# Adjacency blocks fetched two at a time in 2 KB pieces, and one more 16 KB place for loads

### What does this kernel compute?

```python
def reference(x, adj, h, W, b):            # N, F = 8192, 128, all float32
    y = 0.9 * (adj @ x) + 0.1 * h
    x = layernorm(x + y)                   # over the 128 features, eps 1e-5
    A_hat = adj + eye(N)
    d = A_hat.sum(axis=1) ** -0.5
    A_norm = d[:, None] * A_hat * d[None, :]
    return layernorm(x + (A_norm @ x) @ W.T + b)
```

### Which lines change?

Eight row blocks of the first pass (0 to 7) and the second pass fetch two neighbouring groups at once where they can: a fetch is then 4 MB in eight DMAs into two adjoining places, and each contiguous piece is 2 KB. To keep the pieces whole, the columns of a pair of groups are dealt out so that a quadrant of partitions takes 512 neighbouring columns, and, to match, a row block is made of two runs of 256 rows that lie 512 rows apart. Everything that is indexed by rows (h, x, the output) is read and written in two runs; a fetch of one group is eight DMAs of 256 KB in 1 KB pieces. The order of the groups in row blocks 0 to 7 is set by a table, and the order in the last one changes as well. Direct steps in the first pass are kept only in row blocks 0 to 3 (ten before).

```diff
+PAIRS = {0: (0, 1, 2, 3), 1: (0, 1, 2, 3), 2: (1, 2, 3, 0), 3: (1, 2, 3, 0),
+         4: (1, 2, 3, 0), 5: (1, 2, 0, 3), 6: (2, 0, 3, 1), 7: (2, 0, 3, 1)}
...
+        if row in PAIRS:
+            for pair in PAIRS[row]:
+                two = [Load(job, group, True, group < known) for group in (2 * pair, 2 * pair + 1)]
+                if loads and row + pair > 0:
+                    fetch(*two)
+                else:
+                    fetch(two[0])
+                    fetch(two[1])
+            continue
...
+        both = iter(range(known) if row < rows - 1 else (1, 2, 3, 4, 0, 5, 6))
...
+        mine = left[job.row]
+        if len(mine) % 2 == 1:
+            fetch(Load(job, mine[0], False, True))
+        for at in range(len(mine) % 2, len(mine), 2):
+            fetch(*[Load(job, group, False, True) for group in mine[at:at + 2]])
...
-    SLOTS = 3
+    PLACES = 4
...
-    DIRECT_ROWS = 10
+    DIRECT_ROWS = 4
...
-    EARLY, LATE = SLOTS, SLOTS + 1
-    EARLY_LOADS, LATE_LOADS = 9 * GROUPS, BLOCKS * GROUPS - 1
+    EARLY, LATE, ALL_PLACES = PLACES, PLACES + 2, PLACES + 4
+    EARLY_GROUP, LATE_GROUP = 3, 1
...
+        early = LOADS[f.first].job.kind == "first" and LOADS[f.first].row < 2 * EARLY_GROUP + 2
+        usable = [*range(PLACES), *range(EARLY, LATE * early), *range(LATE, ALL_PLACES * (f.first > LAST_X))]
+        if f.count == 2:
+            usable = [place for place in usable if place % 2 == 0]
+        taken = [range(place, place + f.count) for place in usable]
+        users, f.place = min((max(last_user[place] for place in places), places[0]) for places in taken)
...
-    adj_d = adj.rearrange("(n b c) m -> n c b m", b=RB, c=Q)
+    RUNS = 2
+    RUN_BLOCKS = RB // RUNS
+    adj_d = adj.rearrange("(s q e b c) m -> s e q c b m", q=QN, e=2, b=RUN_BLOCKS, c=Q)
...
-        def load_quadrants(eng, k, quadrants):
-            load = LOADS[k]
+        def load_quadrants(eng, f, quadrants):
+
+            group, row = LOADS[f.first].group, LOADS[f.first].row
+            width = f.count * QCOLS
             for q in quadrants:
-                col = load.group * GCOLS + q * QCOLS
-                eng.dma_start(slot_view(k)[q * Q:(q + 1) * Q, :, :],
-                              adj_d[load.row, :, :, col:col + QCOLS]).then_inc(loaded[slot_of[k]], 16)
-
+                col = group // 2 * 2 * GCOLS + q * 2 * QCOLS + group % 2 * QCOLS
+                for i, run in enumerate(runs_of(adj_d, row)):
+                    eng.dma_start(view_of(f)[q * Q:(q + 1) * Q, i * RUN_BLOCKS:(i + 1) * RUN_BLOCKS, :],
+                                  run[:, :, col:col + width]).then_inc(loaded[f.place], 16)
...
             def turn(s):
-                k = s // SPL
-                if s % SPL == 0:
-                    dve.wait_ge(loaded[slot_of[k]], 16 * QN * (use_no[k] + 1))
+                f = fetch_of[s // SPL]
+                if s == SPL * f.first:
+                    dve.wait_ge(loaded[f.place], LANDED * (f.use + 1))
...
-    nc = _bacc.Bacc("TRN2", target_bir_lowering=False, num_devices=1)
+    nc = _bacc.Bacc("TRN2", target_bir_lowering=False, num_devices=1, dynamic_dma_scratch_size=512)
```

More of the change, by code:

```diff
@@ L4, with __init__ @@
 from itertools import accumulate
+class Job:
+    def __init__(self, kind, number, row):
+        self.kind, self.number, self.row = kind, number, row
+        self.begin = self.end = self.first_u = None
 class Load:
-    def __init__(self, row, group, with_x, with_u):
-        self.row, self.group = row, group
+    def __init__(self, job, group, with_x, with_u):
+        self.job, self.row, self.group = job, job.row, group
         self.with_x, self.with_u = with_x, with_u
[L17 to L25, removed]
@@ L28, in plan, with __init__, fetch @@
-def plan(rows, groups, steps_a_load):
-    loads, first, second = [], [], []
+class Fetch:
+    def __init__(self, first, count):
+        self.first, self.count = first, count
+        self.place = self.users = self.use = self.issue_at = None
+PAIRS = {0: (0, 1, 2, 3), 1: (0, 1, 2, 3), 2: (1, 2, 3, 0), 3: (1, 2, 3, 0),
+         4: (1, 2, 3, 0), 5: (1, 2, 0, 3), 6: (2, 0, 3, 1), 7: (2, 0, 3, 1)}
+def plan(rows, groups, steps_a_load):
+    loads, first, second, fetches = [], [], [], []
+    left = {row: list(range(row // 2, groups)) for row in range(rows)}
+    def fetch(*some):
+        fetches.append(Fetch(len(loads), len(some)))
+        for load in some:
+            at = len(loads) * steps_a_load
+            job = load.job
+            job.begin = at if job.begin is None else job.begin
+            job.first_u = at if job.first_u is None and load.with_u else job.first_u
+            job.end = at + steps_a_load - 1
+            loads.append(load)
@@ L30, in plan @@
     for row in range(rows):
         known = row // 2
+        job = Job("first", row, row)
+        first.append(job)
+        if row in PAIRS:
[7 more added lines that the diff above has]
+            continue
         late = {-(-(i + 1) * groups // known) - 1: i for i in range(known)}
@@ L33, in plan @@
         alone = iter(range(known, groups))
-        mine = [Load(row, late[at] if at in late else next(alone), True, at in late) for at in range(groups)]
-        first.append(Job(row, mine, len(loads), steps_a_load))
-        loads += mine
+        both = iter(range(known) if row < rows - 1 else (1, 2, 3, 4, 0, 5, 6))
+        for at in range(groups):
+            fetch(Load(job, next(both) if at in late else next(alone), True, at in late))
     for i in range(rows):
-        row = i // 2 if i % 2 == 0 else rows - 1 - i // 2
@@ L39, in plan @@
[L39 to L42, removed]
+        job = Job("second", i, i // 2 if i % 2 == 0 else rows - 1 - i // 2)
+        second.append(job)
+        mine = left[job.row]
[3 more added lines that the diff above has]
+            fetch(*[Load(job, group, False, True) for group in mine[at:at + 2]])
@@ L45, in graph_resnorm_kernel @@
+    return loads, first, second, fetches
 def graph_resnorm_kernel(nc, x, adj, h, W, b, out):
@@ L73, in graph_resnorm_kernel @@
     HQ = P // 2
-    LOADS, FIRST, SECOND = plan(BLOCKS, GROUPS, SPL)
+    LOADS, FIRST, SECOND, FETCHES = plan(BLOCKS, GROUPS, SPL)
     STEPS = len(LOADS) * SPL
@@ L78, in graph_resnorm_kernel @@
     SLOT0, SLOT1 = -10, STEPS + 28
-    DIRECT_ROWS = 10
+    DIRECT_ROWS = 4
     def direct(s):
         load = LOADS[s // SPL]
-        return s % SPL == 0 and not (load.with_x and load.with_u) and (load.row < DIRECT_ROWS or not load.with_x)
+        alone = load.job.kind == "second" or load.with_x and not load.with_u and load.row < DIRECT_ROWS
+        return s % SPL == 0 and alone
     SPLIT = [s for s in range(STEPS) if not direct(s)]
@@ L129, in graph_resnorm_kernel @@
-    LAST_EARLY = max(k for k in range(len(LOADS)) if slot_of[k] == EARLY)
+    EARLY, LATE, ALL_PLACES = PLACES, PLACES + 2, PLACES + 4
+    EARLY_GROUP, LATE_GROUP = 3, 1
+    LAST_X = max(k for k, load in enumerate(LOADS) if load.with_x and LATE_GROUP <= load.group < LATE_GROUP + 4)
+    LATE_FREE = SPL * LAST_X + SPL
+    last_user = {place: -1 for place in range(LATE)}
+    last_user.update({place: LAST_X for place in range(LATE, ALL_PLACES)})
+    uses = [0] * ALL_PLACES
+    for n, f in enumerate(FETCHES):
+        early = LOADS[f.first].job.kind == "first" and LOADS[f.first].row < 2 * EARLY_GROUP + 2
[4 more added lines that the diff above has]
+        users, f.place = min((max(last_user[place] for place in places), places[0]) for places in taken)
+        mine = range(f.place, f.place + f.count)
+        f.users = sorted({last_user[place] for place in mine} - {-1})
+        f.use = uses[f.place]
+        uses[f.place] += 1
+        f.issue_at = max([SPL * users + SPL - 1 if users >= 0 else -1] + [before.issue_at for before in FETCHES[:n][-1:]])
+        for place in mine:
+            last_user[place] = f.first + f.count - 1
@@ L132, in graph_resnorm_kernel @@
+    fetch_of = [f for f in FETCHES for _ in range(f.count)]
+    LAST_EARLY = max(k for k, f in enumerate(fetch_of) if EARLY <= f.place < LATE)
+    FETCHED_FIRST = 3
     TAKE, BACK, MIX_IN, ROOT, STATS, DEVIATION, INVERT, SCALES, SCALED, NORMAL = 1, 2, 3, 4, 4, 5, 6, 7, 8, 9
@@ L146, in second_at, with runs_of @@
         return [j for j, job in enumerate(SECOND) if job.end + offset == t]
-    adj_d = adj.rearrange("(n b c) m -> n c b m", b=RB, c=Q)
[L149 to L152, removed]
+    RUNS = 2
+    RUN_BLOCKS = RB // RUNS
+    adj_d = adj.rearrange("(s q e b c) m -> s e q c b m", q=QN, e=2, b=RUN_BLOCKS, c=Q)
+    x_v = x.rearrange("(s q e r p) f -> s e q p r f", q=QN, e=2, r=R // RUNS, p=P)
+    h_v = h.rearrange("(s q e r p) f -> s e q p r f", q=QN, e=2, r=R // RUNS, p=P)
+    out_v = out.rearrange("(s q e r p) f -> s e q p r f", q=QN, e=2, r=R // RUNS, p=P)
+    x_d = x.rearrange("(s q e t a) f -> s e q a t f", q=QN, e=2, t=TILES, a=Q)
+    def runs_of(view, row):
```

(102 more changed lines are left out.)

5 lines of the change are left out of this document (3 added, 2 removed).

### Where does the old version spend its time?

One profiled execution on the slowest core, in us unless ns is written; L12 is line 12 of the kernel. 1 busy time (PEld: TensorE's weight loads), 2 busy tenths in 40 slices (PEclk: granted clock), 3 DMA queues, 4 the chain that ended last, 5 costly groups with the idle time before them and its releaser, 6 DMA issues.

```text
span 1674.3 us, 19279 instructions
## 1 busy us (share of the span) xinstructions
PE 1550.0 (93%) x6361; PEld 1146.8 (68%) x6361; DVE 1217.4 (73%) x1393; ACT 836.9 (50%) x1007; POOL 1269.0 (76%) x659
## 2 busy tenths in 40 slices
PE   1798999999999999999999999999998898897887
PEld 1465776777777777888888888887655565565554
DVE  3887787777676676676666655757788789687686
ACT  2464565455455455555545454535354455354454
POOL 3997888788777777677767665768787788686776
PEclk8998999999999999999999999999999999999999
DMA  9999999999999879899777877799999999999995
GB/s 246 282 312 310 316 327 309 296 299 304 260 283 265 251 205 256 227 245 260 216 228 224 246 212 199 224 255 287 307 321 311 313 320 323 292 318 288 284 296 139
DMA packets 466051, 454.40 MB, mean 271 GB/s; under 512 B 15136, under 2 KB 457760, under 8 KB 465952
## 3 DMA queue, kind: packets, MB, share of 16 engines
q1 hardware_dynamic: 254752, 243.44, 53.5%
q10 hardware_dynamic: 211200, 209.74, 43.6%
HBM read 440.53 MB, written 12.58 MB: 271 GB/s over the span
## 4 chain that ended last, share of the span: by engine, by line
PE 63%; DMA 12%; POOL 11%; issue 6%; DVE 3%; ACT 2%; SPq 2%; ACTq 1%; POOLq 0%; DVEq 0%
PE acc_x L537 13%; PE acc_x L530 12%; PE acc_x L531 12%; POOL a_lo L440 10%; DMA chunk<-in_adj_dram 7%; PE acc_x L546 6%; PE acc_u L537 6%; PE acc_u L530 6%; PE acc_u L531 6%; DMA chunk_late<-in_adj_dram 2%; ACT a_hi L666 1%; DVE chunk L793 1%; PE aux L618 1%; ACTq L289 1%; PE acc_u L609 1%
## 5 line engine op out<-in xcount | busy, mean ns | idle before, releaser
L440 POOL TENSOR_TENSOR a_lo<-chunk,a_hi 128x1024 fp32r<-128x1024 f32 x411 | 982.4, 2411 | 307.0 <-PE acc_u L537 151.2
L793 DVE STREAM_TRANSPOSE chunk<-chunk 128x1024 f32<-128x1024 f32 x517 | 616.7, 1216 | 76.3 <-DMA chunk<-in_adj_dram 76.2
L666 ACT ACTIVATE a_hi<-chunk 128x1024 fp32r<-128x1024 f32 x411 | 435.1, 1060 | 441.9 <-DVE chunk L793 204.0
L530 PE MATMUL acc_x<-a_hi,xs 128*128 128x512 f32 x1000 | 423.4, 423 | 4.3 <-ACT a_hi L666 4.2
L798 DVE TENSOR_TENSOR a_lo<-a_ps,a_hi 128x1024 fp32r<-128x1024 f32 x169 | 206.1, 1220 | 292.2 <-PE acc_u L537 176.2
L531 PE MATMUL acc_x<-a_hi,xs 128*128 128x512 f32 x1000 | 392.4, 392 | 0.0
L537 PE MATMUL acc_x<-a_lo,xs 128*128 128x512 f32 x1000 | 361.0, 406 | 30.0 <-POOL a_lo L440 27.2
L666 ACT ACTIVATE a_hi<-a_ps 128x1024 fp32r<-128x1024 f32 x169 | 173.1, 1024 | 155.0 <-PE acc_u L537 69.6
L537 PEld LDWEIGHTS acc_x<-a_lo,xs 128*128 128x128 f32 x1000 | 183.6, 189 | 86.8 <-POOL a_lo L440 45.7
L530 PEld LDWEIGHTS acc_x<-a_hi,xs 128*128 128x128 f32 x1000 | 189.2, 189 | 62.0 <-issue 15.8
L531 PEld LDWEIGHTS acc_x<-a_hi,xs 128*128 128x128 f32 x1000 | 189.1, 189 | 56.0 <-issue 18.0
(11 more groups left out here) (79 smaller groups left out, 1323.6 us busy)
## 6 DMA issues: line engine op xcount, KB each, us to landing
chunk<-in_adj_dram ACTq DMA_DIRECT2D x326, 512.0 KB, 9.0
chunk<-in_adj_dram SPq DMA_DIRECT2D x326, 512.0 KB, 8.8
chunk_late<-in_adj_dram ACTq DMA_DIRECT2D x38, 512.0 KB, 11.1
chunk_late<-in_adj_dram SPq DMA_DIRECT2D x38, 512.0 KB, 11.2
chunk_early<-in_adj_dram ACTq DMA_DIRECT2D x36, 512.0 KB, 8.8
chunk_early<-in_adj_dram SPq DMA_DIRECT2D x36, 512.0 KB, 9.2
rowbuf<-in_x_dram SPq DMA_DIRECT2D x32, 128.0 KB, 6.5
rowbuf<-in_L_gnn_h_dram SPq DMA_DIRECT2D x16, 256.0 KB, 9.1
```

Of the source, the lines that this page charges most:

```text
L440: nc.gpsimd.tensor_tensor(in_bands(lo_tiles(s)), by_tile(a_view(s)), in_bands(hi_tiles(s)).bitcast(fp32), ALU.subtract).then_inc(lo_pool, 1)
L530: nc.tensor.matmul(bank[:, :], high[:, tile + t, :], moving, start=first and t == 0, stop=False)
L666: nc.scalar.activation(in_bands(hi_tiles(s)), source, ACT.Copy).then_inc(hi_ready, 1)
L793: nc.vector.transpose(a_view(s), a_view(s)).then_inc(turned, 1)
```

### How long did it take before?

| what | before |
|---|---|
| time, median of 3 runs | 1682.23 us (1681.6 to 1686.41) |
| profiled execution | 1676.13 us, its span 1674.3 us |
| PE busy | 1550.0 us (93%) |
| POOL busy | 1269.0 us (76%) |
| DVE busy | 1217.4 us (73%) |
| ACT busy | 836.9 us (50%) |
| DMA | 465,952 packets on the two queues of SyncE and ScalarE, 454.40 MB, mean 271 GB/s |
| transposes of a step (L793, 128x1024) | 1216 ns each |

### What did the forecast say?

Loads were taken to bound the early part and whole second pass, PE 800 to 1000 us. Minus 42 (second pass), 12 (first row blocks) and 10 (rows 4 to 9) summed to minus 64: 1618 us, range 1585 to 1665.

### What happened to the run time?

Run time went up by 0.94%.

The changed kernel takes 1698.54 us (median of 4; before 1681.91 us in the same runs): ratio 1.0094, interval 1.0056 to 1.0131, so it is slower by about 0.9%. Its profiled execution has a span of 1698.3 us.

The account below looks back on a forecast made before the run.

Parts of the forecast that it names:

- The first row blocks, bound until about 230 us, give about 12: First pass, first row blocks: loads bind there until about 230 us, so faster 2 KB pieces save about 12 us.
- Rows 4 to 9 lose their 30 fp32 steps: minus 10 where PE is full: First pass, row blocks 4 to 9: fp32 steps of 1.72 us become split steps of 1.38 us, minus 10 us.
- I estimate 10% more rate: minus 45: Second pass, 164 MB at 308 GB/s: 2 KB pieces halve the packets, giving 10% more rate, minus 45 us, taken as 42.
- 72 loads are 420 us, with hand-over some 450: Second pass, next bound: 5.7 us on POOL and 5.9 us on PE per load, some 450 us with row work and hand-over.
- The rival: Piece size does not set the rate; pairs free two at a time and halved transfers add stalls: about 1692 us; slower 0.08.
- hidden under PE: Row blocks 8 to 15: single fetches need twice the issues, which PE's work hides, so no cost was counted.

### Why was the prediction wrong?

The forecast was 1618 us, minus 64: minus 12 from the first row blocks, minus 10 from row blocks 4 to 9, minus 42 from the second pass, and nothing for the start. Measured were 1698.54 against 1681.91 us, plus 16.6, outside the range and on the other side. In the two profiled executions, which are 24.0 us apart, row block 0 lost 18.2 us, row blocks 4 to 7 lost 17.7 and 10 to 15 lost 3.9, and the second pass gave back 14.8.

(The words: a load is 2 MB, a row block times a group of columns; a place holds one load. The first pass goes over row blocks 0 to 15, and some of its loads serve two products. A load is four steps; a direct step goes to TensorE, PE in the rows, in fp32 without being split, and all others are split steps, for which VectorE (DVE), ScalarE (ACT) and GpSimd (POOL) work too.)

1. **The start was left out; it is the main cause of the outcome.** The change fills six places instead of four as soon as it can, and the slices of x, without which no product can start, wait behind this. GpSimd waited 40.9 us for x instead of 28.2, and row block 0 ended at 120.3 us instead of 102.1. With row block 0 alone fetched one group at a time into four places, the wait was 28.5 us, row block 0 ended at 108.8 us, and the kernel took 1679.4 us, ratio to before 1.0005 (0.9975 to 1.0035) instead of 1.0094 (1.0056 to 1.0131). This undoes the measured loss; 11.5 us of it are seen in row block 0, the rest is not traced to a cause. The size of the fetch is not what matters: with single fetches into six places GpSimd waited 40.8 us and row block 0 ended at 118.1 us.

2. **"The first row blocks, bound until about 230 us, give about 12."** They gave 0.1 (row blocks 1 to 3: 169.5 us before, 169.4 after). The failed step is to read a DMA share of 1.11 as "the loads bind". What tells who binds is the wait of the reader: from 102 to 272 us of the kernel before, VectorE waited 9.0 us in all for loads, and GpSimd was busy 86%.

```profile
DVE a_lo L798 <- ACT a_hi L666: 18.3, 7, 4.9
DVE chunk L793 <- DMA chunk<-in_adj_dram: 7.8, 7, 2.0
...
DVE chunk_early L793 <- DMA chunk_early<-in_adj_dram: 1.2, 1, 1.2
```

   (Who waited for whom: us in total, times, longest.) With most loads of the changed kernel cut to an eighth the DMA share fell to 0.19, and the stretch took 167.4 us.

3. **"Rows 4 to 9 lose their 30 fp32 steps: minus 10 where PE is full."** They took 17.0 us more. The price of 1.38 us against 1.72 on PE agrees with the rows, and PE was full. It shows in row blocks 8 and 9: with the direct steps taken from the kernel before they took 137.6 us instead of 140.9. But taking the direct step away also moves the bottleneck. By an estimate from the rows, a load with one product is then four split steps, a third of them through VectorE, which is 4 x 2/3 x 2.40 = 6.4 us on GpSimd and 4 x 1.22 + 4/3 x 1.22 = 6.5 us on VectorE, against 4 x 1.38 = 5.5 us on PE. A load with two products costs PE 11 us. A mean of GpSimd at 76% hid that: it averages loads where PE waits with loads where GpSimd does. In row blocks 4 to 7 PE's busy time stayed (249.2 us before, 250.9 after) and its waits grew from 1.4 to 17.1 us, first before (272 to 522 us), then after (290 to 558 us):

```profile
PE acc_u L609 <- ACT rowbuf L712: 1.4, 2, 0.9
```

```profile
PE acc_x L611 <- POOL a_lo L514: 8.2, 15, 1.2
PE aux L673 <- ACT rowbuf L768: 4.0, 3, 2.3
PE row_ps L665 <- ACT rowbuf L750: 3.5, 3, 1.8
PE acc_u L681 <- ACT rowbuf L784: 1.4, 1, 1.4
```

   So about half of the new waiting is for GpSimd's low parts and half for ScalarE's work on finished rows. Row blocks 4 to 7 took 254.6 us with the direct steps alone taken from the kernel before, 248.7 with the order of the loads alone changed, and 259.8 with both, against 250.6. That the slack of loads with two products evens out the others unless the order puts equal loads side by side fits these numbers, but is argued. The changed kernel's 268.3 has 5.5 to 8.5 us more. Single fetches with the same layout did not take them away (265.4), loads cut to an eighth did not either (265.6), so it is not the bytes; the layout and the transfers of before did (259.9). Both slower forms have ScalarE issue four transfers in a row, 2.05 us in the place looked at. That this is the cause is only argued, since taking all issues off ScalarE starved the kernel of loads.

4. **"I estimate 10% more rate: minus 45", taken as minus 42.** The mechanism holds and the size was too large: no row had a price for a 2 KB piece. By themselves, 2 KB pieces come at 366 GB/s and 1 KB pieces at 347: 5.5%. In the kernel, the second pass took 549.5 us with single fetches of 1 KB pieces and 521.4 with the double fetch: minus 28, or 5.1% (minus 38 against the 511.2 us that the same second pass took in another execution). The net was minus 15 because the other parts give back 13: with single fetches and the transfers of before, but the new places and order, the second pass took 548.9 us, before 536.2. Which of them does it was not tried apart. The Trainium skill (DMA: Bandwidth & Descriptors, "Why small descriptors are slow (HBM only)") gives a fixed overhead of about 3 cycles a packet beside 32 bytes a cycle; worked out from it, an estimate, 2 x (32 + 3) cycles against 64 + 3 is 4.5%. The 5.5% measured here agree roughly.

5. **"72 loads are 420 us, with hand-over some 450."** This was a floor for the second pass. With most loads cut to an eighth it took 485.0 us, 6.7 us a load and not 5.9 or, with hand-over, 6.3, and VectorE waited for no load in it. PE alone was busy for 447.0 us of them, so the 450 left almost nothing for waits between four engines that hand steps to each other. This term did no harm, since the rate gave less than it allowed.

6. **The rival** named pairs that come free two at a time and crowded queues, with about 1692 us. The time was near, the reason mostly not: with single places row blocks 4 to 7 took 265.4 us against 268.3, and the second pass 28 us more. The halved transfers of the single fetches, which the forecast had at nothing ("hidden under PE"), did cost a little in row blocks 10 to 15: 478.9 us, and 475.1 with 512 KB transfers, against 475.0 before.

By stretch the sum is +18.2 - 0.1 + 17.7 - 0.7 + 3.9 - 14.8 = +24.2 us, within rounding the 24.0 by which the two spans differ; the medians differ by 16.6.

### What carries over to other kernels?

Full DMA queues do not show that loads bind: look at how long the engine that reads them waits for them, by stretch, and cut the loads to an eighth if in doubt. More places for prefetch are filled at the start first, in front of the small loads that everything needs; here fewer early fetches removed the loss, and issuing the small loads first, which was not tried, should do the same. When a kernel shortens one engine's step by putting work on the others, price each kind of step on every engine, not on their mean busy share.

### What did the runs show of the hardware that was not expected?

- 1 KB pieces came at 345 to 347 GB/s and 2 KB pieces at 365 to 367 with nothing else running; in the second pass of the kernel before (1 KB) and of the changed one (mostly 2 KB) they came at 305 and 318 (1200 to 1600 us), although the queues with 1 KB pieces were as full (share 1.11 against 1.10 alone). Which part of the other work slows them was not tried.
- 256 KB transfers were as fast as 512 KB ones (346 and 347 GB/s) while many were in flight.
- All loads issued by one engine, on one queue, came at 209 GB/s; on the two queues of SyncE and ScalarE the mean over the changed kernel is 268, and 318 from 1200 to 1600 us, in its second pass.
